# Telling up steps from diagonal ones on TensorE and ScalarE, for the first 64 rows of an alignment

## The chip, the cores and the metric

The kernel runs on one core of a Trainium2 chip. The metric is the device time of one execution, in microseconds (us). Its engines work side by side, each with its own queue of instructions in program order: TensorE (PE; its weight loads are shown apart as PEld), VectorE (DVE), ScalarE (ACT), GpSimd (POOL) and SyncE (SP), which issues the transfers. They wait for each other by semaphores.

## The reference

A decoder layer on x of 4 x 1024 x 256 and a context of 4 x 154 x 256, in three blocks, each with a layer norm behind it:

```python
x = _layernorm(x + _L0_attn_ref(x, ...))          # a gated recurrence over time
x = _layernorm(x + _L0_xattn_ref(ctx_1024, x))    # alignment of the context to x
x = _layernorm(x + _L0_ffn_ref(x, ...))           # product in Fourier space
```

The change concerns the second one. For each batch it takes the distances D between the 154 context rows and the 1024 tokens, computes the cost table of dynamic time warping, and goes back along the cheapest path; each token gets the sum of the context rows that the path visits at it:

```python
r = d_ij + jnp.minimum(jnp.minimum(up, left), diag)     # the table, row by row
...
cd, cu, cl = R[i-1, j-1], R[i-1, j], R[i, j-1]
choice = jnp.argmin(jnp.stack([cd, cu, cl]))            # diagonal, up or left
```

## The kernel before

The first two stages (recurrence; projection, layer norm and distances) fill the span up to about 472 us. Then come `alignment_block` and `output_block`.

The alignment works from both ends at once: 77 rows from the top and 77 from the bottom of the table, each over 1024 tokens cut into 16 lanes of 64 (`W` = 16, `LC` = 64). With 4 batches and 2 directions that makes 128 partitions. The lanes run skewed, so that there are 77 + 15 = 92 rows (`STEPS`).

**Forward part.** TensorE turns the distances into the skewed order, 13 `skew` groups of 2, 6, 8, ..., 8 and 4 rows, with fp32 matmuls of 32x32, into two banks in turn (`turned`); ScalarE copies each group to `Dk` (L1708). VectorE makes the rows one after another: a shuffle of the edge (L1783), the minimum `M` of the row above and its diagonal (L1784), and a scan (L1792) that gives row k+1 of `R`. For every chunk of 16 rows (`CHUNK`; the last chunks are rows 80 to 88 and 88 to 92) it also makes two comparisons of 128x1024: `choose(c, 0)` writes `stay` (L1773) at the step one after the chunk's end, and `choose(c, 1)` writes `up`, which is R[k] > R[k] one to the right, i.e. diagonal dearer than up (L1776), a step later. Both stand between the minimum and the scan of their step. `stay` and `up` are rings of 32 rows.

**Flags.** TensorE combines `stay` and `up` of 8 rows (13 groups) in one bank: twice the first and once the second (L1566, L1567). ScalarE turns them into `F` with a Relu (L1697, `flag_out`). Groups 0 and 1 stand in TensorE's queue behind skew 9, groups 2 and 3 behind the last skew (12), groups 4 to 7 behind the products of the Fourier matrices (16 fp32 matmuls of 128x256 at L1650 and 8 at L1659; called the transform below). Group g waits for the eviction of group g-2. Before it writes `stay` of chunk c, VectorE waits for the flags of chunk c-2: those of groups 0 and 1 at row 49, of 2 and 3 at row 65, of 4 and 5 at row 81, of 6 and 7 at row 89.

**Meeting.** For each of 16 lanes `gather` (L1576, L1577) adds row 77 + lane and its minimum to one bank as soon as VectorE has them. In TensorE's queue stand: flags 4 to 7, gathers 0 to 5, flags 8 to 10, gathers 6 to 15, flags 11 and 12. After the last gather VectorE finds the cheapest crossing (L1800 to L1818), and the backward part follows (L1832 to L1837), one step of 0.71 us for each row.

**ScalarE's queue** there: the 13 copies of distances with the Relu of flags 0 to 3 between, four evictions of the transform (L1716), two of its second half (L1719), 16 scaled copies `pick` (L1721), the Relu of flags 4 to 7, and then those of the crossing rows.

PSUM has 8 banks: `turned` is banks 0 and 1, `diff` (flags of groups 0 to 9) banks 2 and 3, `mfb` (the transform) banks 4 to 7.

Of the kernel before, what the change touches and what calls it, by code (L numbers as in the profile page):

```python
# [6 lines left out]
ACT = mybir.ActivationFunctionType  # L7
# [5 lines left out]
P = 128  # L13
# [1039 lines left out]
LC = T // W  # L1053
# [5 lines left out]
CHUNK = 16  # L1059
# [11 lines left out]
def view(t, off, *dims):  # L1071

    return bass.AP(tensor=t.tensor, offset=t.offset + off, ap=[list(t.ap[0])] + [list(d) for d in dims])
# [332 lines left out]
def alignment_block(nc, dram, HG, Zd, PTa, PTb, Mf, turn, cst):  # L1406
# [9 lines left out]
    with ExitStack() as ctx:  # L1416
        def sb(name, shape, dt=F32):
            return ctx.enter_context(nc.sbuf_tensor(name, shape, dt))

        def sem(name):  # L1420
            return ctx.enter_context(nc.semaphore(name))
# [26 lines left out]

        eyeb, eye2, flip, unit, inside = (turn[k] for k in ("eyeb", "eye2", "flip", "unit", "inside"))
        pick = sb("pick", [P, W, P], BF16)  # L1450
        key = sb("key", [P, LC])
        least = sb("least", [P, 4])
        sq = sb("lanes", [P, 4, L])
# [7 lines left out]
        turned, diff, mfb = bank[0:2], bank[2:4], bank[4:8]  # L1461
        total = bank[0][:, 0:LC]
        back, rest, top = bank[0:2], bank[2:4], bank[4:8]

        ld_f = sem("c_ld_f")
        s_fill, s_eye, pe_m, s_m = (sem("c_" + k) for k in ("fill", "eye", "pe_m", "m"))
        s_init, pe_d, s_d, s_min, s_row, s_edge, s_ch = (sem("c_" + k) for k in ("init", "pe_d", "d", "min", "row", "edge", "ch"))
        s_pick, pe_f, s_f, pe_g, s_meet, pe_i = (sem("c_" + k) for k in ("pick", "pe_f", "f", "pe_g", "meet", "pe_i"))
        s_path, s_in, s_back, s_pre, s_tail = (sem("c_" + k) for k in ("path", "in", "back", "pre", "tail"))
        pe_b, s_y, pe_c, s_pc, pe_t, s_pt, s_pd = (sem("c_" + k) for k in ("pe_b", "y", "pe_c", "pc", "pe_t", "pt", "pd"))  # L1470
        block = ctx.enter_context(nc.Block())

# [8 lines left out]
        GROUPS = list(zip(cuts[:-1], cuts[1:]))  # L1481
        PLAIN = len(GROUPS) - 3
        CHUNK_OF = [max(c for c, (k0, k1) in enumerate(CHUNKS) if k0 <= g0) for g0, g1 in GROUPS]
        MEET = 10
        QUAD = 4
        NQ = STEPS // QUAD
        MIDDLE = 13
# [54 lines left out]
        def _(te):  # L1542
# [14 lines left out]
            def flags(g):  # L1557

                k0, k1 = GROUPS[g]
                te.wait_ge(s_ch, 2 * (CHUNK_OF[g] + 1))  # L1560
                if 2 <= g < PLAIN:
                    te.wait_ge(s_f, g - 1)
                n, r = (k1 - k0) * LC, k0 % RING
                out = flag_bank(k0)
                out = view(out, 0, (1, n))
                te.matmul(out, eye2[:, :], stay[:, r:r + k1 - k0, :], start=True, stop=False)  # L1566
                te.matmul(out, eyeb[:, :], up[:, r:r + k1 - k0, :], start=False, stop=g < PLAIN).then_inc(pe_f, 1)  # L1567

            def gather(lane):

# [65 lines left out]
            for i in range(len(SKEWS)):  # L1636
                skew(i)
                if i in FLAGS_AT:
                    for g in FLAGS_AT[i]:
                        flags(g)  # L1640

            te.wait_ge(ld_f, 80)

            terms = (((0, 0), (1, 1)), ((1, 0), (0, 2)))
            for o in range(2):
                for m in range(KD):
                    n = 0
                    for wi, tr in terms[o]:
                        for k in range(KD):
                            last = te.matmul(mfb[2 * o + m][:, 0:D], wri[:, wi, k, m * P:(m + 1) * P], trg[tr][:, k, :],  # L1650
                                             start=(n == 0), stop=(n == 3))
                            n += 1
                    last.then_inc(pe_m, 1)
            te.wait_ge(s_m, 4)
            for m in range(KD):
# [5 lines left out]
                        n += 1  # L1661
                last.then_inc(pe_m, 1)

            for g in range(4, 8):
                flags(g)
            te.wait_ge(s_d, len(SKEWS))
# [25 lines left out]
        @block.scalar  # L1692
        def _(act):

            def flag_out(k0, k1, bias):
                n = k1 - k0
                act.activation(F[:, k0:k1, 0:LC], view(flag_bank(k0), 0, (LC, n), (1, LC)), ACT.Relu, bias=bias).then_inc(s_f, 1)  # L1697

            def place_middle(n):
                act.wait_ge(pe_c, n + 1)  # L1700
                for q in range(PARTS):
                    out = PTb[L * q:L * q + L, :, 2 * LC * n:2 * LC * (n + 1)].rearrange("p b (i c) -> p b i c", i=2)
                    src = rest[n % 2][0:L, :].rearrange("p (i b c) -> p b i c", i=2, b=B)
                    act.activation(out, src, ACT.Copy).then_inc(s_pc, 1)

            for i, (k0, k1) in enumerate(SKEWS):
                act.wait_ge(pe_d, i + 1)
                act.activation(Dk[:, k0:k1, 0:LC], turned[i % 2][:, 0:(k1 - k0) * LC].rearrange("p (k j) -> p k j", j=LC),  # L1708
                               ACT.Copy).then_inc(s_d, 1)
                if i in FLAGS_AT:  # L1710
                    for g in FLAGS_AT[i]:
                        act.wait_ge(pe_f, g + 1)
                        flag_out(*GROUPS[g], wave[:, MINUS:MINUS + 1])
            for i in range(4):
                act.wait_ge(pe_m, i + 1)
                act.activation(p12[:, i // 2, i % 2, :], mfb[i][:, 0:D], ACT.Copy).then_inc(s_m, 1)  # L1716
            for m in range(KD):
                act.wait_ge(pe_m, 5 + m)
                act.activation(Mf[:, m, :], mfb[m][:, 0:D], ACT.Copy, scale=1.0 / D).then_inc(s_m, 1)  # L1719
            for lane in range(W):  # L1720
                act.activation(pick[:, lane, :], cst["eye"][:, :], ACT.Copy,  # L1721
                               scale=wave[:, SEL + lane:SEL + lane + 1]).then_inc(s_pick, 1)
            for g in range(4, 8):
                act.wait_ge(pe_f, g + 1)
                flag_out(*GROUPS[g], wave[:, MINUS:MINUS + 1])
            ready = [TOP] + [k1 - 1 for k0, k1 in reversed(GROUPS[PLAIN:])]
            for k in reversed(range(EARLY, TOP + 1)):
                if k in ready:
                    act.wait_ge(pe_i, ready.index(k) + 1)
                flag_out(k, k + 1, wave[:, FB + k - EARLY:FB + k - EARLY + 1])  # L1730
            for g in reversed(range(8, PLAIN)):
                flag_out(*GROUPS[g], wave[:, MINUS:MINUS + 1])
            nothing = view(wave[:, :], MINUS, (0, 2), (0, W), (0, K0 - STEPS))
            act.activation(Y0[:, :, :, STEPS:K0], nothing, ACT.Copy, scale=0.0).then_inc(s_tail, 1)
            nothing = view(wave[:, :], MINUS, (0, 2), (0, W), (0, HR - HP))
            act.activation(Y1[:, :, :, 0:HR - HP], nothing, ACT.Copy, scale=0.0).then_inc(s_tail, 1)

            for g in reversed(range(NQ)):
                n = NQ - 1 - g
                act.wait_ge(pe_b, n + 1)  # L1740
                act.activation(Y0[:, :, :, QUAD * g:QUAD * (g + 1)],
                               view(back[n % 2][:, :], 0, (L, 2), (1, W), (LC, QUAD)), ACT.Relu).then_inc(s_y, 1)
                at = HR + STEPS - HP - QUAD * (g + 1)
                act.activation(Y1[:, :, :, at:at + QUAD],
                               view(back[n % 2][:, :], LC * (QUAD - 1) + W, (L, 2), (1, W), (-LC, QUAD)), ACT.Relu).then_inc(s_y, 1)
                if MIDDLE - W // 2 < g <= MIDDLE:
                    place_middle(MIDDLE - g)
                if g < W // QUAD - 1:
                    for i in (1, 0):
                        place_upper(act, g + 1, i).then_inc(s_pt, 1)  # L1750
                        place_lower(act, g + 1, i).then_inc(s_pt, 1)
            for i in (1, 0):
                place_upper(act, 0, i).then_inc(s_pt, 1)

        @block.vector
        def _(dve):
# [22 lines left out]
            for k in range(STEPS):  # L1779
                if k >= 1:  # L1780
                    dve.wait_ge(s_row, k)
                if k >= 1:
                    dve.stream_shuffle(R[:, k + 1, 0:1], R[:, k, DW:RW], shift).then_inc(s_edge, 1)  # L1783
                dve.tensor_tensor(M[:, k % RING, 0:LC], R[:, k, 1:DW], R[:, k, 0:LC], ALU.min).then_inc(s_min, 1)  # L1784
                if k in CHOOSE_AT:
                    choose(*CHOOSE_AT[k])
                if k in SKEW_AT:
                    dve.wait_ge(s_d, SKEW_AT[k] + 1)
                dve.wait_ge(s_min, k + 1)
                if k >= 1:  # L1790
                    dve.wait_ge(s_edge, k)
                dve.tensor_tensor_scan(R[:, k + 1, 1:RW], M[:, k % RING, :], Dk[:, k, :], R[:, k + 1, 0:1],  # L1792
                                       ALU.min, ALU.add).then_inc(s_row, 1)
# [328 lines left out]
```

## Time and profile before

| | |
|---|---|
| median of 3 runs | 690.77 us (689.9 to 692.43) |
| profiled execution | 690.75 us, span 688.9 us |
| PE matmul busy | 590.1 us (86%) |
| DVE busy | 568.1 us (82%) |
| ACT busy | 349.2 us (51%) |
| mean granted TensorE clock | 0.895 of full speed |

Busy shares are means over stages with different limits: what a change is worth has to be read in the stage in which it lies. A clock of 1.00 in a stretch is 2.4 GHz, 0.50 is 1.2 GHz. fp32 matmuls show as two records each.

### The profile page before, as it was taken

How to read it: one execution, taken by the hardware profiler on the slowest of the kernel's cores; microseconds unless marked ns; L12 is line 12 of the kernel's file. 1: busy time of each engine (PE TensorE's matmuls, PEld its weight loads, DVE VectorE, ACT ScalarE, POOL GpSimd, SP SyncE). 2: the span in 40 equal slices, each digit the busy share in tenths (PEclk: the TensorE clock that was granted, in tenths of full speed). 3: DMA queues.
4: the chain of work that ended last, by engine and by line, in shares of the span. 5: the costliest groups of instructions: out<-in, count | busy, mean ns of one | idle time of the engine just before them, and what ended most of it. 6: DMA issues, size and time to landing. Idle time of an engine off the chain costs nothing. (4 is left out here: it accounts for less than half of the span.)

```text
span 688.9 us, 24089 instructions
## 1 busy us (share of the span) xinstructions
PE 590.1 (86%) x10073; PEld 360.5 (52%) x10078; DVE 568.1 (82%) x1826; ACT 349.2 (51%) x788; POOL 11.1 (2%) x26
## 2 busy tenths in 40 slices
PE   9999999999999999999788798997677644757996
PEld 3434444444444444444466576776666433545884
DVE  4258798998989989898988879767899988886995
ACT  3384754646456474664511354553124141856896
POOL 0000000000000000000000220000000000000000
PEclk9999999999999999999989999998558555557999
DMA  9001010100101002000400310002000000000113
GB/s 297 19 1 33 2 31 3 30 0 0 30 0 30 0 0 67 0 30 0 136 19 2 93 23 3 3 2 81 4 5 0 2 2 4 3 3 2 62 61 124
DMA packets 22743, 20.91 MB, mean 30 GB/s; under 512 B 1098, under 2 KB 20869, under 8 KB 22661
## 3 DMA queue, kind: packets, MB, share of 16 engines
q1 hardware_dynamic: 22661, 19.77, 9.2%
q8 instruction: 57, 0.93, 0.6%
q14 instruction: 25, 0.20, 0.1%
HBM read 15.58 MB, written 4.19 MB: 29 GB/s over the span
## 5 line engine op out<-in xcount | busy, mean ns | idle before, releaser
L201 PE MATMUL bank<-x_all 128*128 (+1 forms) x512 | 251.1, 613 | 2.7 <-ACT X L479 1.2
L201 PEld LDWEIGHTS bank<-x_all 128*128 128x128 f32 x512 | 87.1, 189 | 75.4 <-issue 62.6
L1221 PE MATMUL b_bank<-wout,HG 128*128 128x256 f32 x176 | 45.0, 400 | 0.9 <-ACT x_all L462 0.9
L396 ACT ACTIVATE HG<-bank 128x512 f32 (+1 forms) x32 | 19.0, 594 | 47.3 <-PE bank L201 47.3
L580 DVE TENSOR_TENSOR_SCAN S<-keep,lam 128x528 f32<-128x528 f32 x32 | 39.9, 1255 | 2.0 <-DVE St L653 1.2
L694 DVE TENSOR_TENSOR_SCAN H<-lam,E 128x528 f32<-128x528 f32 x32 | 40.2, 1258 | 1.1
L1554 PE MATMUL c_bank<-tri,Zd 32*32 32x32 f32 x1472 | 29.8, 250 | 13.0 <-issue 11.3
L1601 PE MATMUL c_bank<-unit,Zd 32*32 32x32 bf16 x616 | 20.8, 193 | 23.3 <-DVE Zd L1832 19.8
L1554 PEld LDWEIGHTS c_bank<-tri,Zd 32*32 32x32 f32 x1472 | 28.2, 174 | 15.3 <-issue 15.3
L1221 PEld LDWEIGHTS b_bank<-wout,HG 128*128 128x128 f32 x176 | 32.6, 195 | 6.8 <-issue 1.1
L1832 DVE TENSOR_TENSOR_SCAN Zd<-F,Zd 128x65 bf16<-128x65 bf16 x93 | 32.8, 353 | 4.1 <-ACT F L1697 0.8
L1792 DVE TENSOR_TENSOR_SCAN HG<-HG 128x65 f32<-128x65 f32 x92 | 32.5, 353 | 4.5 <-ACT HG L1708 1.1
L233 PEld LDWEIGHTS bank<-idle 128*32 128x32 bf16 x76 | 7.0, 92 | 54.3 <-ACT Ym L419 23.3
L1911 PE MATMUL d_bank<-Mf,x2T 128*128 128x256 f32 x128 | 32.8, 378 | 0.0
L1601 PEld LDWEIGHTS c_bank<-unit,Zd 32*32 32x32 bf16 x616 | 13.3, 98 | 31.3 <-DVE Zd L1832 24.0
L414 ACT ACTIVATE V<-bank,bias 128x512 f32<-128x512 f32 x32 | 20.8, 678 | 17.4 <-PE bank L201 17.4
L1260 PE MATMUL b_bank<-ctxT,x1T 128*32 128x77 f32 x1024 | 23.4, 232 | 6.7 <-DVE Zd L1396 6.6
L439 ACT ACT_TABLE_LOAD x22 | 28.2, 1283 | 0.4
L419 ACT ACTIVATE Ym<-bank 128x128 f32<-128x128 f32 x32 | 8.9, 278 | 37.8 <-PE bank L242 37.8
L407 ACT ACTIVATE lam<-bank,bias 128x384 f32<-128x384 f32 (+1 forms) x36 | 15.9, 478 | 22.8 <-PE bank L201 15.4
L259 PEld LDWEIGHTS bank<-H,x_all 128*32 128x32 f32 x1024 | 11.8, 111 | 26.3 <-DVE H L694 23.7
L479 ACT ACTIVATE X<-bank 128x512 f32<-128x512 f32 x32 | 17.0, 586 | 16.4 <-PE bank L201 16.4
(250 smaller groups left out, 1257.8 us busy)
## 6 DMA issues: line engine op xcount, KB each, us to landing
x_all<-in_x_t SPq DMA_DIRECT2D x16, 256.0 KB, 3.2
x_all<-in_x_tok SPq DMA_DIRECT2D x8, 512.0 KB, 4.4
out_y<-x_all SPq DMA_DIRECT2D x8, 512.0 KB, 2.9
HG<-in_wlv_t SPq DMA_DIRECT2D x2, 1024.0 KB, 9.1
x_all<-in_win_t SPq DMA_DIRECT2D x2, 512.0 KB, 6.6
ctxT<-in_ctx_t SPq DMA_DIRECT2D x1, 616.0 KB, 5.5
HG<-in_win SPq DMA_DIRECT2D x1, 512.0 KB, 5.7
wout<-in_wout_t SPq DMA_DIRECT2D x1, 512.0 KB, 8.5
```

What stands on the lines that cost most here:

```text
L201: return te.matmul(PJ[c][:, :], lhs, xT[:, at(par), k].rearrange("p o b t -> p (o b) t"), start=(k == 0), stop=(k == KD - 1))
L414: act.activation(seg(V[par], c), bank_view(c), ACT.Identity, bias=bias[:, 1, c:c + 1]).then_inc(ev["v"], 1)
L439: act.activation(tab[:, i:i + 1], cst["eps"][:, 0:1], function)
L580: dve.tensor_tensor_scan(flat(S, n), keep[:, :, :].rearrange("p s l -> p (s l)"), flat(lam[par], n), 0.0, ALU.mult, ALU.add).then_inc(s_sc ...
L694: dve.tensor_tensor_scan(h1[:, :, :].rearrange("p s l -> p (s l)"), flat(lam[par], n), E[:, :, :].rearrange("p s l -> p (s l)"), 0.0, ALU. ...
L1221: last = te.matmul(PO[n % 2][:, 0:D], token_tile(HG[:, c], i), wout[:, c, :], start=(c == 0), stop=(c == CT - 1))
L1260: last = te.matmul(PD[jb % 2][L * b:L * b + L, HR * h:HR * h + HR], own, half_rows(ctxT[:, k, b, :], h), start=(k == 0), stop=(k == KD - 1))
L1554: last = te.matmul(turned[i % 2][q, at:at + CW], src, cst["tri"][q, 0, :], start=True, stop=True)
L1601: te.matmul(out, E[q, k, m], plus, start=True, stop=False)
L1792: dve.tensor_tensor_scan(R[:, k + 1, 1:RW], M[:, k % RING, :], Dk[:, k, :], R[:, k + 1, 0:1], ALU.min, ALU.add).then_inc(s_row, 1)
L1832: dve.tensor_tensor_scan(S[:, k, 1:TW], F[:, k, 0:LC + 1], E[:, k, 0:LC + 1], S[:, k, 0:1], ALU.add, ALU.mult).then_inc(s_path, 1)
L1911: last = te.matmul(PF[j % 4][:, 0:D], x2T[:, j % 4, k, :], Mf[:, k, :], start=False, stop=(k == KD - 1))
```

## The change

For the chunks 0 to 3 (rows 0 to 63, `SIGNED = 4`) VectorE no longer makes `up`. In its place TensorE computes, for half a chunk (8 rows, 512 columns) at a time, the difference of two shifted views of `R` in fp32, as a product with the identity and one with its negative `neg`, into bank 6 or 7 (`signs`). ScalarE takes its sign into `up` and then the positive part of that in place, which gives 1 or 0. `compare(c)` stands in TensorE's queue behind skews 5, 8 and 12 for c = 0, 1, 2 (with its `ups(c)` on ScalarE at the same places), and `compare(3)` behind the transform, ahead of flags 4; `ups(3)` stands ahead of the `pick`s. The second half of the transform's first products, which uses banks 6 and 7, waits for the signs of chunk 2. `stay` stays on VectorE for all chunks, and so does `up` of chunks 4 to 6.

```diff
+        neg = sb("neg", [P, P])
+        signs = bank[6:8]
+        SIGNED = 4
+        SIGNED_AT = {5: 0, 8: 1, len(SKEWS) - 1: 2}
+        HALF_CHUNK = CHUNK // 2
+        def chosen(c):
+            return min(c + 1, SIGNED) + 2 * max(c + 1 - SIGNED, 0)
...
             def flags(g):
-                te.wait_ge(s_ch, 2 * (CHUNK_OF[g] + 1))
+                te.wait_ge(s_ch, chosen(CHUNK_OF[g]))
+                if CHUNK_OF[g] < SIGNED:
+                    te.wait_ge(s_up, g + 1)
...
+            def compare(c):
+                if c == 0:
+                    te.wait_ge(s_neg, 1)
+                for h in range(2):
+                    n = 2 * c + h
+                    k0 = HALF_CHUNK * n
+                    te.wait_ge(s_row, k0 + HALF_CHUNK - 1)
+                    if n >= 2:
+                        te.wait_ge(s_sign, n - 1)
+                    out = signs[h][:, 0:HALF_CHUNK * LC]
+                    te.matmul(out, cst["eye"][:, :], view(R[:, k0, :], LC - 1, (RW, HALF_CHUNK), (-1, LC)), start=True, stop=False)
+                    te.matmul(out, neg[:, :], view(R[:, k0, :], LC, (RW, HALF_CHUNK), (-1, LC)),
+                              start=False, stop=True).then_inc(pe_up, 1)
...
                     for g in FLAGS_AT[i]:
                         flags(g)
+                if i in SIGNED_AT:
+                    compare(SIGNED_AT[i])
...
             for o in range(2):
+                if o == 1:
+                    te.wait_ge(s_sign, 2 * (SIGNED - 1))
...
+            compare(SIGNED - 1)
             for g in range(4, 8):
                 flags(g)
...
+            def ups(c):
+                for h in range(2):
+                    n = 2 * c + h
+                    act.wait_ge(pe_up, n + 1)
+                    if n >= 4:
+                        act.wait_ge(pe_f, n - 3)
+                    r = HALF_CHUNK * n % RING
+                    out = up[:, r:r + HALF_CHUNK, :]
+                    act.activation(out, signs[h][:, 0:HALF_CHUNK * LC].rearrange("p (k j) -> p k j", j=LC), ACT.Sign).then_inc(s_sign, 1)
+                    act.wait_ge(s_sign, n + 1)
+                    act.activation(out, out, ACT.Relu).then_inc(s_up, 1)
...
+                if i == 1:
+                    act.activation(neg[:, :], cst["eye"][:, :], ACT.Copy, scale=-1.0).then_inc(s_neg, 1)
+                if i in SIGNED_AT:
+                    ups(SIGNED_AT[i])
...
+            ups(SIGNED - 1)
             for lane in range(W):
                 act.activation(pick[:, lane, :], cst["eye"][:, :], ACT.Copy,
...
-                if k in CHOOSE_AT:
+                if k in CHOOSE_AT and (CHOOSE_AT[k][1] == 0 or CHOOSE_AT[k][0] >= SIGNED):
                     choose(*CHOOSE_AT[k])
```

## Rows read from the trace of the kernel before

**Rows 1.** Busy time by engine and granted clock, the forward part of the alignment.
```profile
core 0: us, PE busy (x) PEld busy (x) DVE busy (x) ACT busy (x) POOL busy (x), PEclk, DMA share, GB/s
...
473.30:550.90 77.60, 55.88 (x1730) 45.73 (x1729) 69.70 (x377) 19.16 (x43) 1.67 (x5) 0.65 0.07 20
```

**Rows 2.** Timeline of VectorE around row 34: start us, us, what.
```profile
500.71 0.35 DVE L1792 TENSOR_TENSOR_SCAN HG<-HG 128x65 f32<-128x65 f32 x1
...
501.30 1.22 DVE L1776 TENSOR_TENSOR up<-HG 128x1024 bf16<-128x1024 f32 x1
502.43 0.35 DVE L1792 TENSOR_TENSOR_SCAN HG<-HG 128x65 f32<-128x65 f32 x1
...
503.14 0.35 DVE L1792 TENSOR_TENSOR_SCAN HG<-HG 128x65 f32<-128x65 f32 x1
```

**Rows 3.** Timeline of TensorE: the transform, flags 4 to 12 and gathers.
```profile
516.62 8.73 PE L1650 MATMUL c_bank<-PTa,PTb 128*128 128x256 f32 x32
...
529.60 0.38 PE L1567 MATMUL c_bank<-up,eyeb 128*128 128x512 bf16 x1
...
535.34 0.59 PE L1566 MATMUL c_bank<-stay,eye 128*128 128x512 bf16 x1 [4.94 <-ACT F L1697]
...
537.62 0.46 PE L1576 MATMUL c_bank<-HG,meet 32*32 32x64 f32 x8 [0.41 <-DVE HG L1784]
...
543.72 0.63 PE L1567 MATMUL c_bank<-up,eyeb 128*128 128x512 bf16 x1 [0.89 <-issue]
...
545.13 0.46 PE L1576 MATMUL c_bank<-HG,meet 32*32 32x64 f32 x8
...
551.46 0.46 PE L1577 MATMUL c_bank<-HG,meet 32*32 32x64 f32 x8
```

**Rows 4.** Timeline of ScalarE: copies of distances, the transform's evictions, picks and flags.
```profile
489.79 0.60 ACT L1708 ACTIVATE HG<-c_bank 128x512 f32<-128x512 f32 x1 [3.13 <-PE c_bank L1554]
...
520.21 0.38 ACT L1716 ACTIVATE PTb<-c_bank 128x256 f32<-128x256 f32 x1 [2.66 <-PE c_bank L1650]
521.93 0.38 ACT L1716 ACTIVATE PTb<-c_bank 128x256 f32<-128x256 f32 x1 [1.34 <-PE c_bank L1650]
...
529.86 4.77 ACT L1721 ACTIVATE pick<-eye,wave 128x128 bf16<-128x128 f32 x16
534.53 1.25 ACT L1697 ACTIVATE F<-c_bank,wave 128x512 bf16<-128x512 f32 x2
```

**Rows 5.** Busy time and granted clock: a stretch of skews, and the transform's start.
```profile
484.00:492.00 8.00, 5.50 (x277) 5.22 (x280) 7.39 (x35) 1.20 (x2) 0.00 (x0) 0.50 0.02 4
...
518.50:520.10 1.60, 1.60 (x6) 1.25 (x5) 1.44 (x11) 0.00 (x0) 0.00 (x0) 0.54 0.00 0
520.10:522.00 1.90, 1.90 (x11) 1.67 (x10) 1.66 (x10) 0.45 (x2) 0.00 (x0) 1.00 0.02 4
```

**Rows 6.** Timeline of TensorE in the skews, with flags 0 and 1.
```profile
498.83 2.57 PE L1554 MATMUL c_bank<-tri,Zd 32*32 32x32 f32 x128 [1.16 <-issue]
502.55 1.83 PE L1554 MATMUL c_bank<-tri,Zd 32*32 32x32 f32 x86 [1.15 <-issue]
504.72 0.63 PE L1567 MATMUL c_bank<-up,eyeb 128*128 128x512 bf16 x1 [0.33 <-issue]
...
506.13 3.27 PE L1554 MATMUL c_bank<-tri,Zd 32*32 32x32 f32 x166
510.29 2.57 PE L1554 MATMUL c_bank<-tri,Zd 32*32 32x32 f32 x128 [0.88 <-issue]
```

**Rows 7.** Timeline of VectorE: the `stay` comparisons of rows 49, 65 and 81.
```profile
513.11 1.22 DVE L1773 TENSOR_TENSOR stay<-HG 128x1024 bf16<-128x1024 f32 x1
...
526.66 1.22 DVE L1773 TENSOR_TENSOR stay<-HG 128x1024 bf16<-128x1024 f32 x1
...
540.30 1.22 DVE L1773 TENSOR_TENSOR stay<-HG 128x1024 bf16<-128x1024 f32 x1
```

**Rows 8.** Groups of ScalarE's instructions: table loads in the first stage.
```profile
L439 ACT ACT_TABLE_LOAD x22 | 28.2, 1283 | 0.4
```

More of the change, by code:

```diff
@@ L1469, in alignment_block @@
         s_path, s_in, s_back, s_pre, s_tail = (sem("c_" + k) for k in ("path", "in", "back", "pre", "tail"))
+        s_neg, pe_up, s_sign, s_up = (sem("c_" + k) for k in ("neg", "pe_up", "sign", "up"))
         pe_b, s_y, pe_c, s_pc, pe_t, s_pt, s_pd = (sem("c_" + k) for k in ("pe_b", "y", "pe_c", "pc", "pe_t", "pt", "pd"))
```

## The prediction

> **What bounds the kernel now.** I read the granted clock and the span first, then the busy time by stretch, then the timelines of VectorE, TensorE and ScalarE over the forward part of the alignment, the only place that the diff touches. The profiled execution took 690.75 us with a span of 688.9 us, so 1.85 us lie around the span; the median of the runs shown is 690.77 us. I make the sum against 690.75, and the two are the same for this purpose.
>
> In the forward part [rows 1] VectorE is busy 69.7 of 77.6 us, the rest being hand-over gaps of a few hundredths between its own dependent instructions. One row of the recurrence (shuffle, minimum, scan) takes 0.71 us; a row that also carries an `up` comparison takes 1.72 us, from the scan at 500.71 to that at 502.43 [rows 2]. So VectorE sets the time of this part, and each comparison is worth 1.72 - 0.71 = 1.01 us there, not its 1.22 us of duration. That is the view which speaks for the change. The view against it is the same row read for TensorE: 55.9 us busy of 77.6, all of it in an order written out by hand, and with work behind it for which VectorE waits by semaphore.
>
> **What is removed.** Four of the seven `up` comparisons (chunks 0 to 3, at rows 18, 34, 50 and 66): 4 x 1.01 = 4.05 us off VectorE's chain. The three `up`s of chunks 4 to 6 stay.
>
> **What TensorE gets.** Four calls of `compare`, each four fp32 matmuls of 128x512, against the identity and its negative. No such matmul stands in this stretch; the nearest are the 16 fp32 matmuls of 128x256 of the transform, at the same clock gate. Each shows as two records. One block of 4 matmuls (8 records) begins at 516.62 and its eviction starts at 520.21; the next eviction is at 521.93 [rows 3, 4]. So 8 records take about 3.5 us in the first block and 1.72 us in the second, and the granted clock says why: 0.50 to 0.54 before 520.1, 1.00 after (1.2 and 2.4 GHz) [rows 5]. With twice the columns, 8 records are 3.4 us at the high clock and 6.9 us at the low one. The skews in front run at the low one [rows 5]. If the clock rises as it did there, after some 3.5 us of closed work, a `compare` that starts low does half its work in 3.5 us and the rest in 1.7: **5.2 us**. I take that between the bounds 3.4 and 6.9.
>
> Part of it is given back. TensorE's skew runs in lots of 128 matmuls, 2.57 us busy and then 1.15 us idle with nothing to wait for ("issue"), 3.72 us in all. After the four flag matmuls of 504.72 to 506.13 it ran 166 matmuls without a gap, and the way from 502.55 to 510.29, 252 matmuls and the flags, took 7.74 us where 252/128 x 3.72 = 7.3 are usual [rows 6]. So some 1.7 us of flags cost 0.4: one gap is absorbed for each interruption. I take 1.2 us off for each of the two `compare`s inside the skews: net 4.0 each (bounds 2.2 and 6.9, the latter if no gap is absorbed).
>
> **Where it lies on the path.** Rows 7 and 15 are long there when skew 5 ends at about 489.7 its eviction is the one at 489.79 of [rows 4], so `compare(0)` waits for nothing; `compare(1)` needs row 31, done too. TensorE has a lead of several rows on the skewed distances: those of skew 6 come some 4 us late and row 40 is not reached before 504. But the same queue makes the flags, and VectorE waits for them before it writes over the ring:
>
> - *First stall.* `choose(2, 0)` at row 49 waits for flags 0 and 1. They end at about 506.2 now [rows 6] and the comparison starts at 513.11 [rows 7]. After: flags at 506.2 + 8.0 = 514.2; VectorE, two `up`s earlier, arrives at 513.11 - 2.0 = 511.1. It stalls 3.1 us (bounds 0 and 8.9).
> - *`choose(3, 0)`* waits for flags 2 and 3: 516.6 + 8.0 = 524.6 against 526.66 - 3.0 + 3.1 = 526.7 [rows 3, 7]. No stall.
> - *`compare(2)`* stands before the transform: 524.6 + 5.2 = 529.8. The transform takes 516.62 to 529.60 now; it then starts at the high clock and saves the 1.7 us of its slow first block, so it ends at 529.8 + 13.0 - 1.7 = 541.1 [rows 3]. Its wait for the signs of half-chunks 4 and 5 is covered by its first two blocks (3.4 us) against one ScalarE pass of 0.6.
> - *`compare(3)`* has the high clock: 541.1 + 3.4 = 544.5. Then flags 4 and 5, 0.9 us: 545.4.
> - *Second stall.* `choose(4, 0)` at row 81 waits for flags 5: 540.30 - 4.05 + 3.1 = 539.4 [rows 7], so it waits 6.0 us. VectorE is now 3.1 + 6.0 - 4.05 = 5.1 us late.
>
> **What is queued behind `compare(3)`.** This is the largest part. On ScalarE `ups(3)` stands ahead of the 16 `pick`s, which run under the transform's end now and are off the path; and flags 6 waits for the eviction of flags 4, which stands behind the `pick`s. The trace of before already shows that link: TensorE idle 4.94 us for ScalarE at 535.34 [rows 3]. It is covered today because the first gather waits for row 77 anyway. After the change, from 544.5: last sign and positive part, two passes of the size of the 0.60 us eviction and their hand-over, 1.3; the `pick`s 4.7 (529.86 to 534.53); from there to the end of flags 7, 534.53 to 537.2, 2.7 [rows 3, 4]; gathers 0 to 5 at 0.43 each, 2.6; flags 8 to 10, 1.8 (to 545.13); gathers 6 to 15, 4.3 at the pace that the five gathers from 545.13 keep. Sum 17.4, so the last gather ends at 561.9, where it ends at 551.46 + 0.46 = 551.9 now [rows 3]. VectorE, 5.1 us late, has its last row at about 556, so the gathers decide: **+10.0 us**. The clock will probably rise within this closed run of flags and gathers; I take 1.0 off for it. The search for the crossing, the backward part and the output stage follow as before. Sum: 690.75 + 9.0 = **699.8 us**.
>
> ScalarE's own additions (8 signs, 8 positive parts, one scaled copy, about 10 us) otherwise lie in waits for TensorE, which are 2.9 to 3.1 us long between evictions of the skews; the 8 evictions of distances that now stand behind an `ups` come at worst 1.3 us later, with several rows of lead. Without that cover they would cost the skews, which VectorE needs, their 1.2 us each. The wait for `neg` costs nothing: it is made at skew 1.
>
> A rule to hold against this. ScalarE's table loads cost 1.283 us each, as the rows of the first stage show [rows 8]; none stands in the alignment. The Trainium skill ("ScalarE: Activation LUTs", "Table sets: the hidden batching unit") says that cheap functions such as relu, copy and identity are in every table set, and does not name sign among these. If sign were missing from the set with the square root, there would be one load before the first sign, hidden, and one before the first deviation of the output stage, on the path: 1.3 us more by the row, and by the page's about 2.66 us for a switch, 2.7. I leave it out of the sum; no run here shows it yet.
>
> **Rivals.**
> 1. *The comparisons are hidden (faster).* The 4.05 us come through whole, 686.7 us, if TensorE is never late: flags 1 before 511.1, flags 5 before 536.2, and the last gather at 547.9. The last is the hard one: with 17.4 us behind it `compare(3)` would have to end at 530.5, where the transform alone ends at 529.6. It takes a `compare` of next to nothing net, or gathers and `pick`s that close up far better than their rows. The point from which it decides is 1.5 us net a `compare`: then both stalls are gone and the kernel is some 1 to 2 us faster. For it: the issue gaps of the skews, 1.15 us in each 3.72. Against it: even the high clock gives 3.4 us, and the clock granted there is 0.50.
> 2. *The clock is high where I have it low.* Every `compare` 3.4 us, net 2.2 in the skews: the transform ends at 516.6 + 4.4 + 3.4 + 11.3 = 535.7, `compare(3)` at 539.1, the last gather at 556.5 less 1.0: +3.6, 694.4 us. Against it: [rows 5], where the skews hold the low level and a rise takes closed work first.
> 3. *The clock is low throughout the first three.* 6.9 us each, gaps absorbed: 516.6 + 11.4 + 6.9 + 13.0 = 547.9, `compare(3)` 551.3, last gather 568.7: +16.8, 707.6 us. For it: after the flags at 515 it took until 520.1 to rise.
> 4. *The tables* (above): the forecast plus 1.3, 701.1 us.
>
> **How the numbers follow.** The forecast with its own spread (696 to 705) has 0.76, rival 4 with it 0.03. Rival 3 has 0.08, rival 2 0.09, rival 1 0.04. A change of 0.5% is 3.45 us, about what a measurement of this kernel can tell from none: the bounds are 687.3 and 694.2. Faster: rival 1, 0.04. Same: the lower half of rival 2 and its mixtures with rival 1, 0.07. Slower: the rest, 0.89. The range 694 to 707.5 reaches from rival 2 to rival 3 and leaves out some 0.08 below and 0.05 above.
>
> **What would show it.** Right: the matmuls of `compare` as 32 records, some of 0.43 and some of 0.86 us spacing; VectorE idle before the `stay` comparisons of rows 49 and 81, released by TensorE's flags or ScalarE behind them; TensorE idle some 5 us before flags 6 for ScalarE's eviction, with the `pick`s right ahead of it; the gathers back to back, ending long after VectorE's last row. Wrong: flags 0 and 1 finished before 511; fp32 matmuls of 512 columns at less than 0.43 us a record; gathers that wait for VectorE's minimum, as now; a slower backward part or output stage; a table load in the alignment.

## The result, and the profile after

The changed kernel takes 696.99 us (median of 5 runs, 693.15 to 697.54) against 690.77 us before. The ratio is 1.0077 (95% interval 1.0057 to 1.0097), that is +5.3 us, or +6.2 by the medians. It is slower, as forecast, by some two thirds of the 9.0 us predicted.

The profiled execution of the changed kernel was the fastest of its five, 693.15 us with a span of 691.4. So it shows the shape of the loss and too little of its size. A later run of the same kernel (696.91 us, span 695.1, called the typical run here) gives the size. Below both are used, and it is said which.

VectorE's row first, the forward part again [rows 1]: start to end of the stretch, then busy time of each engine, and the granted clock.

```profile
core 0: us, PE busy (x) PEld busy (x) DVE busy (x) ACT busy (x) POOL busy (x), PEclk, DMA share, GB/s
473.00:551.00 78.00, 64.57 (x1655) 47.64 (x1652) 65.97 (x376) 28.94 (x59) 1.61 (x5) 0.78 0.06 20
```

VectorE is down from 69.7 to 66.0 us busy, TensorE up from 55.9 to 64.6 and ScalarE from 19.2 to 28.9. The work went where the diff puts it; the question is what waits. The view of waits in the alignment of the profiled run names it (who waits, for whom, total us, times, longest us):

```profile
ACT up L1747 <- PE c_bank L1593: 9.0, 8, 2.2
...
PE c_bank L1564 <- issue: 7.0, 7, 1.2
PE c_bank L1578 <- ACT F L1729: 5.8, 1, 5.8
...
DVE stay L1823 <- PE c_bank L1579: 3.7, 1, 3.7
...
DVE least L1850 <- PE c_bank L1604: 2.8, 1, 2.8
```

Two lines are VectorE's, and both are new: it waits for flags before a `stay`, and for the last gather. The 3.7 + 2.8 us are more than the 4.05 us that it was spared. The wait of TensorE for `F` is the old one of [rows 3], 4.94 us then, and is no longer covered. Its idle time "for issue" in the skews fell from 11.3 to 7.0 us: that part of the comparisons is free.

The first comparison, TensorE's timeline of the profiled run (start us, us, what), and then the same place in the typical run:

```profile
488.70 1.97 PE L1592 MATMUL c_bank<-HG,eye 128*128 128x512 f32 x2
490.51 1.04 PE L1593 MATMUL c_bank<-HG,neg 128*128 128x512 f32 x2
```

```profile
489.16 2.08 PE L1592 MATMUL c_bank<-HG,eye 128*128 128x512 f32 x2
491.02 1.92 PE L1593 MATMUL c_bank<-HG,neg 128*128 128x512 f32 x2
492.73 1.71 PE L1592 MATMUL c_bank<-HG,eye 128*128 128x512 f32 x2
494.27 1.04 PE L1593 MATMUL c_bank<-HG,neg 128*128 128x512 f32 x2
```

A matmul (two records) is started every 1.7 to 1.9 us at the low level and every 0.85 to 0.88 at the high one. In the profiled run the second matmul is already fast, in the typical one only the fourth. The windows give the clock beside it, profiled run and then typical run:

```profile
488.70:490.40 1.70, 1.70 (x4) 0.84 (x3) 1.51 (x11) 0.60 (x1) 0.00 (x0) 0.50 0.00 0
490.40:493.20 2.80, 2.80 (x7) 0.94 (x5) 2.46 (x16) 1.23 (x2) 0.00 (x0) 0.99 0.00 0
```

```profile
491.00:492.70 1.70, 1.70 (x3) 0.67 (x2) 1.49 (x9) 0.00 (x0) 0.00 (x0) 0.50 0.00 0
492.70:494.20 1.50, 1.50 (x3) 0.67 (x2) 1.34 (x9) 1.19 (x2) 0.00 (x0) 0.53 0.00 0
494.30:495.20 0.90, 0.90 (x3) 0.17 (x1) 0.82 (x6) 0.00 (x0) 0.00 (x0) 1.00 0.00 0
```

So `compare(0)` took 4.5 us in the one and 6.1 in the other. Flags 1, behind `compare(1)`, end 2.9 us later in the typical run, and 2.3 of that is the length of the first two comparisons. That decides the first stall. VectorE at row 49, profiled and typical (compare [rows 7]):

```profile
511.00 1.22 DVE L1823 TENSOR_TENSOR stay<-HG 128x1024 bf16<-128x1024 f32 x1
```

```profile
513.32 1.23 DVE L1823 TENSOR_TENSOR stay<-HG 128x1024 bf16<-128x1024 f32 x1 [2.37 <-PE c_bank L1579]
```

The rest is alike in both. TensorE of the typical run, from the transform on; compare [rows 3]:

```profile
527.69 7.07 PE L1681 MATMUL c_bank<-PTa,PTb 128*128 128x256 f32 x32
535.23 3.72 PE L1690 MATMUL c_bank<-PTa,PTb 128*128 128x256 f32 x16 [0.47 <-ACT PTb L1765]
538.79 1.02 PE L1592 MATMUL c_bank<-HG,eye 128*128 128x512 f32 x2
...
542.26 0.38 PE L1578 MATMUL c_bank<-stay,eye 128*128 128x512 bf16 x1
...
549.11 0.59 PE L1578 MATMUL c_bank<-stay,eye 128*128 128x512 bf16 x1 [5.82 <-ACT F L1729]
...
550.90 0.46 PE L1603 MATMUL c_bank<-HG,meet 32*32 32x64 f32 x8
...
553.99 0.34 PE L1603 MATMUL c_bank<-HG,meet 32*32 32x64 f32 x8
...
557.64 0.21 PE L1604 MATMUL c_bank<-HG,meet 32*32 32x64 f32 x1 [1.20 <-issue]
```

What ScalarE does in the 5.82 us before 549.11, and VectorE's two waits:

```profile
542.46 0.60 ACT L1747 ACTIVATE up<-c_bank 128x512 bf16<-128x512 f32 x1 [0.48 <-PE c_bank L1593]
543.09 0.63 ACT L1749 ACTIVATE up<-up 128x512 bf16<-128x512 bf16 x1
543.62 4.76 ACT L1771 ACTIVATE pick<-eye,wave 128x128 bf16<-128x128 f32 x16
548.29 1.24 ACT L1729 ACTIVATE F<-c_bank,wave 128x512 bf16<-128x512 f32 x2
```

```profile
543.33 1.22 DVE L1823 TENSOR_TENSOR stay<-HG 128x1024 bf16<-128x1024 f32 x1 [4.86 <-PE c_bank L1579]
...
558.09 0.22 DVE L1850 TENSOR_REDUCE least<-c_bank 128x1 f32<-128x64 f32 x1 [3.21 <-PE c_bank L1604]
```

The search for the crossing begins at 558.09 in the typical run, 6.1 us later than before (span +6.2), and 2.2 later in the profiled one (span +2.5). The first scan and this search, before:

```profile
473.38 0.35 DVE L1792 TENSOR_TENSOR_SCAN HG<-HG 128x65 f32<-128x65 f32 x1 [0.54 <-ACT HG L1708]
...
552.01 0.23 DVE L1800 TENSOR_REDUCE least<-c_bank 128x1 f32<-128x64 f32 x1
```

and in the profiled run:

```profile
472.96 0.35 DVE L1842 TENSOR_TENSOR_SCAN HG<-HG 128x65 f32<-128x65 f32 x1 [0.53 <-ACT HG L1753]
...
554.25 0.23 DVE L1850 TENSOR_REDUCE least<-c_bank 128x1 f32<-128x64 f32 x1 [2.84 <-PE c_bank L1604]
```

The stages ahead of the alignment are not equally long in each execution: the first scan is at 473.38 before, at 472.96 in the profiled run and at 472.86 in the typical one, and in the traces below it lies between 472.2 and 476.4. Counted from that scan, the crossing comes after 78.6 us before, 81.3 in the profiled run (+2.7) and 85.2 in the typical one (+6.6). VectorE's account gives the same: 2.4 + 4.9 + 3.2 us of waits for TensorE, one new wait of 0.3 between two of its own instructions, less 4.05, is 6.7. From the crossing to the end it is 136.9 us before, and 137.0 and 137.2 after. So the whole loss is made between the first scan and the crossing; the backward part and the output stage are as they were.

### The profile page after: what moved, and what is told of

It is laid out like the page before. It is cut to its first block and busy times, and to the rows that moved or that the text cites. A ratio compares the mean times of both kernels' runs of the same rounds, so it can differ in the third digit from the quotient of the medians.

```text
span 691.4 us, 24184 instructions
## 1 busy us (share of the span) xinstructions
PE 598.0 (86%) x10110; PEld 361.8 (52%) x10110; DVE 563.9 (82%) x1822; ACT 358.9 (52%) x805; POOL 11.1 (2%) x26
## 5 line engine op out<-in xcount | busy, mean ns | idle before, releaser
L1221 PE MATMUL b_bank<-wout,HG 128*128 128x256 f32 x176 | 43.5, 390 | 2.3 <-DVE x_all L1361 1.4
L414 ACT ACTIVATE V<-bank,bias 128x512 f32<-128x512 f32 x32 | 20.8, 677 | 17.4 <-PE bank L201 17.4
L479 ACT ACTIVATE X<-bank 128x512 f32<-128x512 f32 x32 | 17.0, 589 | 16.4 <-PE bank L201 16.4
```

The costliest lines, as they stand in the source:

```text
L414: act.activation(seg(V[par], c), bank_view(c), ACT.Identity, bias=bias[:, 1, c:c + 1]).then_inc(ev["v"], 1)
L1221: last = te.matmul(PO[n % 2][:, 0:D], token_tile(HG[:, c], i), wout[:, c, :], start=(c == 0), stop=(c == CT - 1))
```

## The experiments

Ratios are to the kernel before, with 95% intervals. Its median was 690.07 us beside the first four kernels, 690.43 beside the next four and 690.57 beside the last four.

### The `pick`s ahead of the transform's evictions

```diff
             # ScalarE
+            for lane in range(W):
+                act.activation(pick[:, lane, :], ...)
             for i in range(4):
                 act.wait_ge(pe_m, i + 1)
...
             ups(SIGNED - 1)
-            for lane in range(W):
-                act.activation(pick[:, lane, :], ...)
```

> The changed kernel with one thing moved: on ScalarE the 16 picks stand ahead of the transform's evictions instead of behind the last signs. Theory A (the chain behind the last comparison decides: signs, picks, eviction of flags 4, flags 6, gathers): the picks' 4.7 us leave the chain, VectorE's last row decides again, and the kernel gains the 2.8 us that VectorE waits for the last gather in the profile of the changed kernel: 694.2 us where the changed kernel has 697.0. Theory B (VectorE's stall at row 81 sets the end): no change, 697.

Measured: 692.92 us (692.59 to 694.65), ratio 1.0048 (1.0034 to 1.0062), against 1.0086 for the changed kernel in its repetition. Theory A holds, and the gain is somewhat over its 2.8 us. Flags 6 wait 1.15 us in place of 5.8, and the gathers are hardly late:

```profile
542.29 1.23 DVE L1823 TENSOR_TENSOR stay<-HG 128x1024 bf16<-128x1024 f32 x1 [4.58 <-PE c_bank L1579]
...
554.01 0.22 DVE L1850 TENSOR_REDUCE least<-c_bank 128x1 f32<-128x64 f32 x1 [0.15 <-PE c_bank L1604]
```

So the `pick`s behind `compare(3)` were worth some 3 us: 2.6 (0.38%) by the ratios, 3.6 by the medians, and 3.1 by the wait for the last gather, 0.15 us in place of 3.21. What is left is the stalls: 1.68 at row 49 (at 512.55) and 4.58 at row 81, with the 0.3 and 0.15, less the 4.05 taken off, is +2.7; counted from the first scan the crossing is 2.6 later than before.

### Flags 4 and 5 ahead of the transform, on TensorE alone

```diff
+            for g in range(4, 6):
+                flags(g)
             te.wait_ge(ld_f, 80)
...
             compare(SIGNED - 1)
-            for g in range(4, 8):
+            for g in range(6, 8):
                 flags(g)
```

> The changed kernel with flags 4 and 5 ahead of the transform in TensorE's queue, ScalarE's queue as it is. VectorE's stall of 3.7 us at row 81 goes. Theory A (the chain through the picks to the gathers decides): the last gather stays where it is, VectorE only waits longer for it: 697, within 1 us. Theory B (the stall decides): 3.7 us less, 693.3 us.

Measured: 699.38 us (697.96 to 700.17), ratio 1.0126 (1.0111 to 1.0141): slower than the changed kernel, and neither theory had it. The stall at row 81 is gone, but its place is taken by one at row 89, which waits for flags 6 and 7, and these still stand behind the `pick`s. TensorE, then VectorE:

```profile
529.59 0.38 PE L1578 MATMUL c_bank<-stay,eye 128*128 128x512 bf16 x1 [0.96 <-issue]
...
530.02 1.24 PE L1683 MATMUL c_bank<-PTa,PTb 128*128 128x256 f32 x5
...
551.81 0.63 PE L1579 MATMUL c_bank<-up,eyeb 128*128 128x512 bf16 x1 [7.06 <-ACT F L1731]
```

```profile
553.33 0.69 DVE L1825 TENSOR_TENSOR stay<-HG 128x512 bf16<-128x512 f32 x1 [6.47 <-PE c_bank L1579]
...
560.98 0.23 DVE L1852 TENSOR_REDUCE least<-c_bank 128x1 f32<-128x64 f32 x1 [3.20 <-PE c_bank L1604]
```

The transform began at 530.02 and not 527.69. The moved flags take 2.0 us there (from 528.03), and 1.0 of it is flags 5 waiting for the signs of their half-chunk: the view names no releaser, but the code has them wait for `s_up`, and ScalarE is done with it at 529.49. The alignment also began 0.6 us later in this execution (first scan at 473.49), and what stands ahead of the flags was 0.3 shorter. The tail behind `compare(3)` moved with it, and the last gather is 2.9 us later than in the typical run, 2.3 counted from the first scan. Here the tail on TensorE sets the end, so taking a stall from VectorE bought nothing, and what was put ahead of that tail was paid.

### The differences from the upper halves of the numbers, in bf16

The numbers are read through a bf16 view of `R`, so near ties are told wrongly here; everything else is done as in the changed kernel.

```diff
-                    te.matmul(out, cst["eye"][:, :], view(R[:, k0, :], LC - 1, ...), start=True, stop=False)
-                    te.matmul(out, neg[:, :], view(R[:, k0, :], LC, ...), ...)
+                    te.matmul(out, eyeb[:, :], view(R16, 2 * (RW * k0 + LC - 1) + 1, ...), start=True, stop=False)
+                    te.matmul(out, neg[:, :], view(R16, 2 * (RW * k0 + LC) + 1, ...), ...)
```

> The changed kernel with the differences as bf16 matmuls on the upper halves of the fp32 values, so that near ties are told wrongly; number and place of the matmuls, waits and ScalarE's work stay. One record of 0.21 to 0.43 us in place of two of 0.43 to 0.86: 0.9 to 1.7 us for a call of compare in place of 3.4 to 5.2. Theory A (TensorE's fp32 time is the cost): the stalls go, the transform ends about 1 us later than before the change and the gathers catch up with VectorE: 687 to 688 us, faster than the kernel before by about 3. Rival (ScalarE's signs and the waits are the cost): above 693.

Measured: 687.15 us (686.81 to 687.23), ratio 0.9953 (0.9940 to 0.9966). With the same order, the same waits and ScalarE's work as it was, the loss is gone, so it hung on the length of the comparisons. TensorE and VectorE:

```profile
488.97 0.61 PE L1593 MATMUL c_bank<-HG,eyeb 128*128 128x512 bf16 x1
489.37 0.63 PE L1594 MATMUL c_bank<-HG,neg 128*128 128x512 bf16 x1
489.80 0.63 PE L1593 MATMUL c_bank<-HG,eyeb 128*128 128x512 bf16 x1
490.23 0.63 PE L1594 MATMUL c_bank<-HG,neg 128*128 128x512 bf16 x1
...
515.99 7.07 PE L1682 MATMUL c_bank<-PTa,PTb 128*128 128x256 f32 x32
```

```profile
548.28 0.23 DVE L1851 TENSOR_REDUCE least<-c_bank 128x1 f32<-128x64 f32 x1
```

A comparison is four records, 1.7 us at the low level; the transform starts 11.7 us earlier than in the typical run, and VectorE waits neither for flags nor for the last gather. Its 4.05 us came through as 3.7 (552.01 - 548.28) in the profile, 3.6 counted from the first scan, and 2.9 in the median. This is what rival 1 foresaw for a `compare` that is short enough.

### All of `compare(3)`, flags 4 to 7 and the `pick`s ahead of the transform

```diff
             # TensorE
+            compare(SIGNED - 1)
+            for g in range(4, 8):
+                flags(g)
             te.wait_ge(ld_f, 80)
...
-                    te.wait_ge(s_sign, 2 * (SIGNED - 1))
+                    te.wait_ge(s_sign, 2 * SIGNED)
...                          # and the same lines taken out behind the transform
             # ScalarE: signs, evictions of flags 4 to 7 and picks, in this order,
             # ahead of the transform's four evictions
+            ups(SIGNED - 1)
+            for g in range(4, 8): ...
+            for lane in range(W): ...
```

> The changed kernel with the last compare, its signs, flags 4 to 7 with their evictions and the picks all ahead of the transform. TensorE does the same work. Both stalls and the pick link are gone unless flags 1 come after 511. The transform ends near 541, the gathers follow at 0.27 to 0.43 us each and end within 1 us of VectorE's last row: VectorE's 4.05 us less should show, 687 to 689 us, less than before the change. If TensorE's total work bounds the stretch whatever the order, 694 or more.

Measured: 690.06 us (687.52 to 692.65, 12 runs), ratio 1.0001 (0.9988 to 1.0013). The loss is gone, but the gain expected is not there. The profiled run, the second shortest of the twelve at 687.96 us, has no stall at the flags, yet TensorE is still the later engine at the end:

```profile
549.08 0.22 DVE L1850 TENSOR_REDUCE least<-c_bank 128x1 f32<-128x64 f32 x1 [1.43 <-PE c_bank L1604]
```

Counted from the first scan its crossing is 2.5 us earlier than before, so in this execution the gain is there. Why the twelve lie as far apart as 687.52 and 692.65 is not shown: the mean granted clock was 0.915 at 687.96 and at 692.65 alike, and only one of them has a trace. The stages ahead of the alignment alone can differ by some us, as the next kernels show.

### The changed kernel again

> The changed kernel once more, beside the others of this call: 695 to 697 us, and a spread of several us from run to run with the lower times where the mean granted clock is higher. Theory A: the spread comes from how long TensorE's first fp32 matmuls of a call run at the low clock.

Measured: 696.86 us (695.57 to 697.25, 6 runs), ratio 1.0086 (1.0068 to 1.0104). It stands with the first result, and its trace is the typical run shown above. The spread is 1.7 us, and the lower times do not go with the higher mean clock, as was expected: 695.57 us had 0.909, 695.88 had 0.914 and 696.91 had 0.912.

### Three chunks, and two, in place of four

```diff
-        SIGNED = 4
+        SIGNED = 3        # and 2, with SIGNED_AT = {5: 0, 8: 1}
...
-                    te.wait_ge(s_sign, 2 * (SIGNED - 1))
+                    te.wait_ge(s_sign, 2 * SIGNED)
...
-            compare(SIGNED - 1)      # TensorE
...
-            ups(SIGNED - 1)          # ScalarE
```

> Three chunks in place of four on TensorE, so that no compare stands behind the transform; VectorE makes one up more (1.0 us). Theory A: the chain loses compare(3) and its signs, 3.4 + 1.3 us; VectorE's last row then comes near the last gather: 4 to 4.7 us less than the changed kernel, 692 to 693 us. If each chunk gave its 1.0 us and the loss were a fixed cost, it would be slower than with four: 698.

> Two chunks on TensorE, compares behind skews 5 and 8 only. Theory A: the transform starts some 8 to 10 us late and not 12 to 14; the last gather comes at about 552, as before the change, since the picks still stand behind the late transform: 690 to 691 us. If a compare inside the skews cost its full 5 us on the path, 694 or more.

Measured: three chunks 692.35 us (690.26 to 693.58), ratio 1.0018 (1.0004 to 1.0032); two 691.25 us (690.14 to 693.36), ratio 1.0013 (1.0000 to 1.0026). Both lie where they were expected. Taking out `compare(3)` alone brings back 4.5 us of the median; the stall at row 81 is gone, and the wait for the last gather is 0.84 us in place of 3.21. So most of the loss hung on the one comparison behind the transform, as the forecast has it. The trace of three chunks is of an execution of 693.58 us whose first scan is at 476.36, 3.0 us later than before; from there to the crossing it takes 78.2 us against 78.6, so what makes this execution long lies ahead of the alignment. Why the median is still above that before is not shown. What stays is row 49, 1.42 us with three chunks and in the trace of two chunks

```profile
514.47 1.23 DVE L1821 TENSOR_TENSOR stay<-HG 128x1024 bf16<-128x1024 f32 x1 [3.01 <-PE c_bank L1579]
```

which eats the 2.0 us that two chunks take off VectorE, and more. The last gather is not waited for there.

### Two chunks with the `pick`s early, and with `compare(1)` behind flags 0 and 1

```diff
         SIGNED = 2
-        SIGNED_AT = {5: 0, 8: 1}
+        SIGNED_AT = {5: 0, 9: 1}      # in the second kernel only
```

Both have the `pick`s ahead of the transform's evictions, as above.

> Two chunks on TensorE and the picks ahead of the transform's evictions. Theory A: TensorE is no longer late for the gathers, only VectorE's stall at row 49 of 0 to 2 us is left of the price, and its 2.0 us less show in part: 688 to 689.5 us, faster than before the change and, by the shorter way, about as good as moving flags and picks with four chunks. If the late transform still decides, 690 to 691.

> Two chunks on TensorE, picks ahead of the transform, and the second compare behind skew 9 and its flags 0 and 1 instead of behind skew 8. Theory: what kept the version with two chunks from gaining was VectorE's stall at row 49 of 0.2 to 3.0 us, by how long the low clock lasted. Flags 1 now follow one compare and not two: no stall, VectorE's 2.0 us show, 688.4 us with a spread under 1.5. If the stall was not it, 691.

Measured: with the `pick`s early 691.38 us (689.67 to 693.69), ratio 1.0015 (1.0001 to 1.0029): nothing gained over two chunks, so the expectation (688 to 689.5) was wrong to see the `pick`s on the path there. With `compare(1)` behind the flags 689.70 us (688.47 to 691.69), ratio 0.9990 (0.9981 to 0.9998), 1.7 us better, and row 49 no longer waits. So one comparison behind flags 0 and 1, and not ahead of them, takes the stall away. But 688.4 us with a spread under 1.5 was expected, and the median is 1.3 higher with a spread of 3.2: of VectorE's 2.0 us less, 0.9 show in the median and 1.4 in the trace, counted from the first scan. Both traces are of the shortest execution of their kernel, and the one with the `pick`s alone early waits only 0.18 us at row 49; that its longer executions wait longer there fits, but no trace shows it.

### Three chunks, the second comparison behind flags 0 and 1, with flags 4 to 7 and the `pick`s ahead of the transform

The moves tried above, together: `SIGNED = 3`, `SIGNED_AT = {5: 0, 9: 1, 12: 2}`, flags 4 to 7, their evictions and the `pick`s ahead of the transform.

> Three chunks on TensorE, the second compare behind flags 0 and 1, and flags 4 to 7 with their evictions and the picks ahead of the transform. Theory: no VectorE stall at rows 49, 65, 81 and 89, and a last gather that is not late: VectorE's 3.0 us show, 687.4 us. If TensorE's total decides here too, 689 or more.

Measured: 687.59 us (686.62 to 688.74), ratio 0.9956 (0.9943 to 0.9969). It computes all that the reference asks for, and is faster than both kernels. VectorE waits for no flags; rows 49, 65 and 81, and the crossing:

```profile
511.20 1.22 DVE L1821 TENSOR_TENSOR stay<-HG 128x1024 bf16<-128x1024 f32 x1
...
523.74 1.22 DVE L1821 TENSOR_TENSOR stay<-HG 128x1024 bf16<-128x1024 f32 x1
...
537.28 1.22 DVE L1821 TENSOR_TENSOR stay<-HG 128x1024 bf16<-128x1024 f32 x1
...
549.24 0.23 DVE L1848 TENSOR_REDUCE least<-c_bank 128x1 f32<-128x64 f32 x1
```

Row 81 comes at 537.28 against 540.30 in [rows 7], 3.02 us earlier; 0.2 of it is an earlier start, and counted from the first scan it is 2.8, the three `up`s at 1.01 each less the new wait of 0.3. The median is down 3.0 us, and 687.4 was expected.

### The order alone, on the kernel before

Flags 4 to 7, their evictions and the `pick`s ahead of the transform, with no `compare` at all.

> The kernel before the change, all comparisons on VectorE, with flags 4 to 7, their evictions and the picks ahead of the transform. Control for the order: VectorE's chain is as long as before, 690.4 us, within 1 us. If the order itself gains, 688.

Measured: 690.57 us (689.84 to 692.78), ratio 1.0003 (0.9993 to 1.0013). The order gives nothing by itself; the gain above comes from the comparisons taken off VectorE.

### Every difference computed twice

The output is that of the changed kernel; each pair of matmuls runs once for nothing.

```diff
+                    te.matmul(out, cst["eye"][:, :], ..., start=True, stop=False)
+                    te.matmul(out, neg[:, :], ..., start=False, stop=True)
                     te.matmul(out, cst["eye"][:, :], ..., start=True, stop=False)
                     te.matmul(out, neg[:, :], ..., start=False, stop=True).then_inc(pe_up, 1)
```

> The changed kernel with every difference computed twice in a row, the second overwriting the first: 16 more fp32 matmuls, 32 records of 0.43 us at the high clock. Theory (TensorE's time for the differences goes one to one into the end): 13.8 us more, 710 to 711 us. If part of the price is a fixed one (the waits, ScalarE), the same 13.8 still come on top; if TensorE still had slack, less than 10.

Measured: 708.42 us (707.19 to 709.65), ratio 1.0258 (1.0244 to 1.0271), so 11.9 us over the changed kernel by the ratios (0.0172 of 690.6). VectorE's waits at rows 49 and 81:

```profile
519.06 1.23 DVE L1825 TENSOR_TENSOR stay<-HG 128x1024 bf16<-128x1024 f32 x1 [8.24 <-PE c_bank L1579]
...
555.23 1.23 DVE L1825 TENSOR_TENSOR stay<-HG 128x1024 bf16<-128x1024 f32 x1 [11.01 <-PE c_bank L1579]
```

The four calls of `compare` take 9.0, 8.2, 7.8 and 6.9 us in this trace, 31.9 together against 18.9 in the typical run: 13.0 more, where 4 x 3.47 = 13.9 would be the same work at the high level alone. The crossing is 12.0 us later than in the typical run, 12.1 counted from the first scan, and 708.4 us is less than the 710 to 711 expected. So nearly all of what is added to `compare` is paid.

## Why the prediction was right in kind and 2.8 us too high

The forecast was 699.8 us and the result 696.99. The terms, forecast against the two traces; all times in us:

| step of the prediction | forecast | typical run | profiled run |
|---|---|---|---|
| `compare` 0, 1, 2, 3 | 5.2, 5.2, 5.2, 3.4 | 6.1, 5.2, 4.1, 3.5 | 4.5, 4.6, 3.9, 3.5 |
| first stall, row 49 | 3.1 | 2.4 | none |
| stall at row 65 | none | none | none |
| transform starts | 529.8 | 527.7 | 524.2 |
| flags after `compare(3)` start | 544.5 | 542.3 | 538.8 |
| second stall, row 81 | 6.0 | 4.9 | 3.7 |
| from the end of `compare(3)` to the last gather | 17.4 - 1.0 | 15.8 | 15.5 |
| late at the crossing | +9.0 | +6.1 | +2.2 |
| the same, counted from the first scan | | +6.6 | +2.7 |

**Removal: right, but for 0.3 us.** A step from which the `up` is gone takes 0.71 us from scan to scan. But VectorE waits once for itself, 0.34 us at 497.11 in the profiled run, where it did not before, and the last kernel with three chunks gained 2.8 us at row 81 for three.

**`compare`: the mechanism right, the sum right by luck.** All four sum to 18.9 us in the typical run, 19.0 forecast, because two errors of opposite sign cancel; in the profiled run they sum to 16.4. The first is longer than 5.2, since the low level lasted 5.1 us of it and not the 3.5 of the transform's block. The third is shorter: only its first matmul took 1.5 us, the others 0.87. Flags 2 and 3 run right ahead of it, so TensorE had been busy without a gap for longer than `compare` itself; but the same flags ran ahead of the transform before the change, and there the low level lasted 3.5 us behind them [rows 5]. So the place alone does not explain the 1.5. And the third is the one that starts the transform.

**Gaps absorbed: mis-sized.** The forecast took one gap of 1.2 us for each of two comparisons, 2.4. `compare(0)` and `(1)` are 11.3 us long. Flags 3 end 7.0 us late (523.6 against 516.6), which is 7.5 counted from the first scan, so 3.8 came back: 1.4 more than forecast, against 0.9 more in length. The waits say the same: "for issue" in front of the skews' matmuls 11.3 us before and 8.2 in the typical run, 3.1 less (7.0 in the profiled one), and the waits of 0.33 and 0.34 us ahead of flags 0 to 3 are gone. The transform began 2.1 us sooner than forecast: 0.5 from here, 1.1 from `compare(2)`, and 0.5 from an alignment that began earlier, which has nothing to do with the change.

What the forecast counts as 128, 166 and 252 matmuls in the skews [rows 6] are records: 128 of them are 64 fp32 matmuls of 32x32, one skew group of 8 rows. The times are read rightly, so no sum changes by it.

**The tail behind `compare(3)`: right, but for the clock.** Signs 1.4 us (1.3 forecast), `pick`s 4.7, to the end of flags 7 2.6 (2.7): as written. Gathers 0 to 5 took 2.1 (2.6), flags 8 to 10 1.0 (1.8), gathers 6 to 15 4.1 (4.3). The clock rose in the gathers, as supposed, and gave 1.5 us and not 1.0; in the last ten lanes it gave only 0.2, because they met an issue gap of 1.20 us at 557.64. The kernel with early `pick`s shows that the link is causal and worth some 3 us.

**What decided.** "So the gathers decide" held: VectorE waited 3.21 us for the last one. The two stalls, 2.4 + 4.9 less 4.05, would alone make +3.2, and +3.5 with the wait of 0.3.

**The rivals.** Rival 1 (hidden) fell for four fp32 comparisons in this order. The bf16 differences show that it comes true with short ones, 1.7 us each at the low level before any gap is absorbed, and the last kernel with three chunks shows it for three fp32 ones in another order. Rival 2 (high clock, +3.6) is not the mechanism, since the granted clock was 0.50 at the first comparison, but the profiled run's +2.4 lies nearer to its +3.6 than to the forecast, with comparisons 2.4 us shorter in sum than in the typical run. Rival 3 (+16.8) fell: in neither trace did a comparison run wholly at the low level. Rival 4 fell: the alignment holds no table load, and the whole kernel has as many as before. The Trainium skill ("ScalarE: Activation LUTs", "Table sets: the hidden batching unit") does not name sign among the functions in every set; here no table load was added, and a sign of 128x512 takes 0.60 us.

The range held both the first result and its repetition. Why the low stretch of the first `compare` is 1.7 us long in one run and 5.1 in another, in the same program, was not settled.

## What to carry to other kernels

A lower busy share does not make moved work free. Find in its new queue what stands behind it and who waits for that; where the data allow it, put the work behind those, not ahead. Here three comparisons cost 0.2% or gained 0.4%, by the order alone. Price a matmul by the clock that the profile grants at that place and by its type: four comparisons with bf16 differences, at the same places, gained 0.5% where those in fp32 lost 0.8%.

## What the runs showed of the hardware

- **The same kernel at two lengths of the low level.** In the changed kernel the first fp32 matmuls ran at 0.50 for 1.7 us in one run and for 5.1 in another. These two executions begin the alignment within 0.1 us of each other and reach the crossing 3.8 us apart, of which 2.4 are the length of the four comparisons. Its first five runs spread over 4.4 us, the six of the repetition over 1.7, and the five with bf16 differences over 0.4. The mean clock of a run does not order them: of the first five the fastest had the highest (0.916) and the slowest the lowest (0.907), but of the repetition the fastest had 0.909 and the next 0.914. The Trainium skill ("TensorE: Matmul & The Clock Gate", Part 1) says that how many matmuls run at the low clock differs from run to run, and counts it as under 1% of a span. The two traces agree: they differ by 2.4 us (0.3%) in the comparisons and by 3.7 (0.5%) in the whole span. For a change that costs 6.2 us this is still much.
- **Issue gaps are a reserve.** In the skews TensorE is idle, mostly for 0.9 to 1.2 us, after lots of 128 records (64 small fp32 matmuls), and waits for nothing that the profile shows. Large matmuls put in between used some of these gaps up: 11.3 us of comparisons delayed the flags behind them by 7.5. In the gathers of the typical run a gap of 1.20 us stayed at a granted clock of 1.00.
- **Gathers.** The lanes of a gather, eight fp32 matmuls of 32x64 each (sixteen records), follow each other 0.43 us apart at the low level, and some 0.22 at the high one.
- **An execution's first part moves too.** The first scan of the alignment lies between 472.2 and 476.4 us in the fourteen traces, ahead of everything that the change touches. Differences of a few tenths between two traces are only safe when counted from there.
